# Opening of a transformer kernel: weight scales from Gram products on TensorE, and ScalarE clears the diagonal

## The diff under test

The sum of squares of a weight is now taken by TensorE: the upper 16 bits of each float32, read as bfloat16 with a step of two, are multiplied with themselves, 128 columns at a time, and accumulated in one 128 x 128 product, of which VectorE takes the diagonal and its sum; a product with ones adds up the partitions. These products, the trace and the scale of the next weight stand between the chunks of the present one. All high halves are made on ScalarE. ScalarE clears the block-diagonal operand by copies with a scale of zero. The gathers of the second and third tile wait for the first half of q's weight. The second tile's transposes stand behind step 0's scores, and the last weight (b) is split within step 0. A constant of scaling is changed with the scales. Names of removed and new semaphores and the split of `expert_weights` into its high and its low half are left out here.

```diff
-QKV_DOWN = 2.0 ** -21
+QKV_DOWN = 2.0 ** -16
...
-        ps_norm = (ps_a[:, D:2 * D], ps_t[:, :])
+        ps_norm = [(ps_a[:, b:b + P], ps_a[:, b + HALF:b + HALF + 1]) for b in (D, 0, D, 0)]
...
-            for i in range(3):
+            gather(0)
+            pool.wait_ge(S["wq0_in"], 16)
+            for i in range(1, 3):
                 gather(i)
             rstd(0, "stat1", mv1, rs1, "rstd1")
-            rstd(1, "stat1", mv1, rs1, "rstd1")
-            pool.wait_ge(S["experts"], 1)
-            g.memset(diag_words, 0.0).then_inc(S["diag0"], 1)
-            pool.wait_ge(S["diag0"], 1)
             pool.wait_ge(S["gather2"], 16)
+            pool.wait_ge(S["diag0"], 4)
             pool.wait_ge(S["q_lo"], 1)
             for r in range(G):
                 q = slice(32 * r, 32 * r + 32)
                 g.tensor_copy(diag[q, 1, :, q], q_lo[q, :].rearrange("p (t b) -> p t b", b=32)).then_inc(S["dq_lo"], 1)
                 pool.wait_ge(S["dq_lo"], r + 1)
+
+            rstd(1, "stat1", mv1, rs1, "rstd1")
...
+            def trace_weight(name):
+
+                n = "qkvb".index(name)
+                dve.wait_ge(S["gram"], 2 * n + 2)
+                link(v.tensor_tensor(on_diag, ps_norm[n][0], ident, ALU.mult))
+                v.tensor_reduce(traces[:, n:n + 1], on_diag, AX.X, ALU.add).then_inc(S["traced"], 1)
+                dve.wait_ge(S["traced"], n + 1)
+
             def scale_weight(name):
 
                 n = "qkvb".index(name)
-                peaks(n + 1, NQ)
                 gb = gmax[:, n:n + 1].bitcast(I32)
-                link(v.tensor_reduce(gmax[:, n:n + 1], ps_norm[n == 3][:, HALF:HALF + NQ], AX.X, ALU.max))
+                dve.wait_ge(S["spread"], n + 2)
+                v.tensor_copy(gmax[:, n:n + 1], ps_norm[n][1]).then_inc(S["summed"], 1)
+                dve.wait_ge(S["summed"], n + 1)
                 link(v.tensor_scalar(gb, gb, EXP_MASK, None, ALU.bitwise_and))
                 link(v.tensor_scalar(gb, gb, 0.5, float(127 << 22), ALU.mult, ALU.add))
                 if n < 3:
...
                     ins = v.tensor_scalar(fac[:, 5:6], down[:, 3:4], 1 / X_SCALE, None, ALU.mult)
                 ins.then_inc(S["scale"], 1)
 
-            def weight_lo(name):
+            def weight_lo(name, chunks):
 
                 n = "qkvb".index(name)
-                done = sum(len(ACT_CHUNKS[m]) for m in "qkvb"[:n])
-                for k in range(KC):
-                    if k in ACT_CHUNKS[name]:
-                        done += 1
-                        dve.wait_ge(S["whi"], done)
-                    else:
-                        n_dve[0] += 1
-                        dve.wait_ge(S["wlo"], KC * n + k - SHIFT + 1)
-                        v.tensor_scalar(wsplit[name][:, k, 0, :], stage(KC * n + k), up[:, n:n + 1], None, ALU.mult)                            .then_inc(S["whd"], 1)
-                        dve.wait_ge(S["whd"], n_dve[0])
+                for k in chunks:
+                    dve.wait_ge(S["whi"], KC * n + k + 1)
                     v.scalar_tensor_tensor(wsplit[name][:, k, 1, :], stage(KC * n + k), up[:, n:n + 1],
                                            wsplit[name][:, k, 0, :], ALU.mult, ALU.subtract).then_inc(S["wlo"], 1)
...
             peaks(0, 6)
-            link(v.tensor_copy(gmax[:, 4:10], ps_norm[0][:, HALF:HALF + 6]))
-            first_norm(0, 0, "gather0", 16)
-            norm_apply(0, 0, mv1, rs1, "rstd1", "xn1")
+            link(v.tensor_copy(gmax[:, 4:10], ps_a[:, D + HALF:D + HALF + 6]))
             dve.wait_ge(S["al_in"], 16)
             coefficients()
-            expert_weights()
+            dve.sem_inc(S["coefs"], 1)
+            expert_hi()
+            first_norm(0, 0, "gather0", 16)
+            expert_lo()
             dve.sem_inc(S["experts"], 1)
+            norm_apply(0, 0, mv1, rs1, "rstd1", "xn1")
+            trace_weight("q")
+            scale_weight("q")
             split_lo(0, x1T, "x1_hi", "x1_lo")
-            first_norm(1, 1, "gather1", 16)
-            norm_apply(1, 1, mv1, rs1, "rstd1", "xn1")
-            scale_weight("q")
-            weight_lo("q")
+            weight_lo("q", range(0, 5))
+            trace_weight("k")
+            weight_lo("q", range(5, 7))
+            scale_weight("k")
+            weight_lo("q", range(7, KC))
+            weight_lo("k", range(0, 2))
             evac(0, 0)
             evac(0, 1)
-            dve.wait_ge(S["scale"], 1)
             add_bias(0, 0)
-            scale_weight("k")
-            weight_lo("k")
+            weight_lo("k", range(2, 5))
+            trace_weight("v")
+            weight_lo("k", range(5, 7))
+            scale_weight("v")
+            weight_lo("k", range(7, KC))
             low_q(0)
-            scale_weight("v")
+            weight_lo("v", range(0, 2))
             evac(0, 2)
             evac(0, 3)
-            dve.wait_ge(S["scale"], 2)
             add_bias(0, 1)
-            weight_lo("v")
+            weight_lo("v", range(2, 5))
+            trace_weight("b")
             dve.wait_ge(S["k_hi"], 1)
             v.tensor_tensor(kT2[:, 1, :], kvT, kT2[:, 0, :], ALU.subtract).then_inc(S["k_lo"], 1)
+            weight_lo("v", range(5, 7))
+            scale_weight("b")
+            weight_lo("v", range(7, KC))
+            first_norm(1, 1, "gather1", 16)
             dve.wait_ge(S["k_lo"], 1)
             evac(0, 4)
+            norm_apply(1, 1, mv1, rs1, "rstd1", "xn1")
             evac(0, 5)
-            dve.wait_ge(S["scale"], 3)
             add_bias(0, 2)
-            split_lo(1, x1T, "x1_hi", "x1_lo")
-            low_v(0)
-            scale_weight("b")
 
             back = 1.0 / (X_SCALE * QKV_DOWN)
             link(v.scalar_tensor_tensor(fac[:, 3:4], down[:, 0:1], back * back * HD ** -0.5, down[:, 1:2],
...
             link(v.tensor_scalar(fac[:, 6:7], down[:, 4:5], 1 / X_SCALE, None, ALU.mult))
             link(v.scalar_tensor_tensor(fac[:, 7:8], down[:, 5:6], 2.0, up[:, 3:4], ALU.mult, ALU.mult))
             link(v.tensor_tensor(fac[:, 7:8], fac[:, 7:8], down[:, 6:7], ALU.mult))
-            weight_lo("b")
+            split_lo(1, x1T, "x1_hi", "x1_lo")
...
                     shifted_scores(j)
+                    if first:
+                        low_v(j)
                     row_sums(j)
 
+                if first:
+                    weight_lo("b", range(KC // 2))
                 if more:
                     evac(j + 1, 0)
+                if first:
+                    weight_lo("b", range(KC // 2, KC))
+                    dve.wait_ge(S["wlo"], 4 * KC)
...
-            def sum_squares(name, halves=(0, 1)):
-
-                n = "qkvb".index(name)
-                for h in halves:
-                    act.wait_ge(S[f"w{name}{h}_in"], 16)
-                    for k in (2 * h, 2 * h + 1):
-                        if NQ * n + k > 0:
-                            act.wait_ge(S["sumsq"], NQ * n + k)
-                        a.activation(dump, stage(KC * n + 2 * k, 2), ACT.Square, accum_out=ssq[:, n, k:k + 1])                            .then_inc(S["sumsq"], 1)
-
-            def weight_hi(name):
+            def weight_hi(name, chunks=range(KC)):
...
+            def clear(k, src):
+
+                a.activation(diag_words[:, D * k:D * (k + 1)], src, ACT.Copy, scale=0.0).then_inc(S["diag0"], 1)
+
+            act.wait_ge(S["lora_in"], 16)
+            act.wait_ge(S["coefs"], 1)
+            clear(3, lb_in)
+            clear(2, lb_in)
+            act.wait_ge(S["experts"], 1)
+            clear(0, lb_in)
+            act.wait_ge(S["diag0"], 3)
+            clear(1, lb_in)
             hi_of(0, x1T, "x1t_ps", "x1_hi")
-            sum_squares("q")
             weight_hi("q")
-            sum_squares("k")
             weight_hi("k")
             high_q(0)
-            act.wait_ge(S["diag0"], 1)
-            place_q_hi(0)
-            sum_squares("v")
+            act.wait_ge(S["diag0"], 4)
+            act.wait_ge(S["q_hi"], 1)
+            place(0, d_hi, "dq_hi", range(2))
+            weight_hi("v", range(KC // 2))
             act.wait_ge(S["biased"], 2)
             a.activation(kT2[:, 0, :], kvT, ACT.Copy).then_inc(S["k_hi"], 1)
-            weight_hi("v")
-            sum_squares("b")
+            weight_hi("v", range(KC // 2, KC - 1))
+            place(0, d_hi, "dq_hi", range(2, G))
+            weight_hi("v", range(KC - 1, KC))
             hi_of(1, x1T, "x1t_ps", "x1_hi", 6)
             high_v(0)
-            weight_hi("b")
...
                 place_v_lo(j, (0,))
+                if isinstance(j, int) and j == 0:
+                    place_v_lo(j, (1, 2, 3))
+                    weight_hi("b")
                 act.wait_ge(S["pT_d"], j + 1)
                 a.activation(pT2[:, 0, :], pT, ACT.Copy).then_inc(S["p_hi"], 1)
                 if last:
                     copy_hidden(j - 1, ps_hs2)
-                place_v_lo(j, (1, 2, 3))
+                if not (isinstance(j, int) and j == 0):
```

(86 more changed lines are left out.)

## What the kernel has to compute

```python
h = 2 * Re(sum_n C * A^t)                 # state-space kernel, 64 x 64 rows of 1024
h = concatenate([h, text_embedding(ids)]) # 64 x 32 gathered rows of 1024: 6144 rows in all
xn = layernorm(h)
q, k, v = (xn @ w.T + b for w, b in ...)  # three 1024 x 1024 weights, 32 heads of 32
# attention stands between the heads of one and the same row: 32 x 32 scores per row
h = h + softmax(q @ k.T / sqrt(32)) @ v
y = layernorm(h)
h = h + y @ W_base.T + moe_lora(y)        # fourth weight; 8 experts of rank 8, top 2
```

## Baseline

| | us |
|---|---|
| median of three runs (2505.61 to 2507.82) | 2506.98 |
| the profiled execution, and its span | 2506.09, 2504.3 |
| TensorE busy (matmul) | 2410.1 (96%) |
| VectorE busy | 1865.5 (74%) |
| ScalarE busy | 1427.0 (57%) |
| GpSimd busy | 638.3 (25%) |

### One profiled run, no edit

One profiled execution on the slowest core, in us unless ns is written; L12 is line 12 of the kernel. 1 busy time (PEld: TensorE's weight loads), 2 busy tenths in 40 slices (PEclk: granted clock), 3 DMA queues, 4 the chain that ended last, 5 costly groups with the idle time before them and its releaser, 6 DMA issues.

```text
span 2504.3 us, 44646 instructions
## 1 busy us (share of the span) xinstructions
PE 2410.1 (96%) x18052; PEld 1259.6 (50%) x18052; DVE 1865.5 (74%) x2724; ACT 1427.0 (57%) x1584; POOL 638.3 (25%) x700
## 2 busy tenths in 40 slices
PE   3689999999999999999999999999999999999996
PEld 1245555555555555555555555555555555555553
DVE  6677777777777777777777777777777777777775
ACT  4756666665545554555455555555555556554653
POOL 1014544541102322232223222322232223222200
PEclk9799999999999999999999999999999999999998
DMA  7000000001000000000000000000000000000000
GB/s 310 1 18 22 21 35 30 22 22 38 17 20 29 16 12 12 20 15 12 12 20 13 14 12 20 12 15 12 20 12 15 12 20 12 15 12 20 9 9 18
DMA packets 21781, 60.71 MB, mean 24 GB/s; under 512 B 2928, under 2 KB 11248, under 8 KB 20720
## 3 DMA queue, kind: packets, MB, share of 16 engines
q1 hardware_dynamic: 19440, 51.89, 5.4%
q0 software_dynamic: 2304, 8.39, 1.0%
HBM read 32.75 MB, written 27.53 MB: 24 GB/s over the span
## 4 chain that ended last, share of the span: by engine, by line
PE 85%; DVE 6%; issue 6%; ACT 2%; POOL 1%; DMA 1%; DVEq 0%; POOLq 0%; ACTq 0%
PE pj L1007 70%; PE ps_a L1015 4%; PE ps_t L1001 3%; PE ps_t L993 2%; PE ps_a L1016 2%; PE pj L1139 2%; PE ps_a L1118 1%; DVE area L595 1%; DVE area L514 1%; DVE stat L494 1%; ACT area L816 1%; DMA area<-in_table,idx_all 0%; POOL area L401 0%; DVE area L519 0%; DVE area L715 0%
## 5 line engine op out<-in xcount | busy, mean ns | idle before, releaser
L1007 PE MATMUL pj<-area 128*128 128x512 f16 x9216 | 2035.8, 381 | 25.1 <-DVE area L595 17.0
L1007 PEld LDWEIGHTS pj<-area 128*128 128x128 f16 x9216 | 891.9, 98 | 1083.7 <-issue 45.0
L401 POOL TENSOR_TENSOR area<-area,smax 128x1024 f32<-128x1024 f32 x48 | 91.9, 1914 | 1294.6 <-DVE smax L676 1294.6
L868 ACT ACTIVATE area<-d_hi 32x1024 f16<-32x1024 f16 x384 | 403.2, 1050 | 7.2
L868 ACT ACTIVATE area<-area 32x1024 f16<-32x1024 f16 x380 | 400.6, 1054 | 9.3
L514 DVE STREAM_TRANSPOSE area<-pj 128x512 f32<-128x512 f32 x288 | 307.0, 1068 | 48.0 <-PE pj L1007 47.9
L519 DVE SCALAR_TENSOR_TENSOR area<-area,biasT 128x1024 f32<-128x1024 f32 x144 | 203.9, 1416 | 5.2
L655 DVE SCALAR_TENSOR_TENSOR area<-pj,fac,area 128x512 f32<-128x512 f32 x96 | 67.7, 746 | 164.9 <-PE pj L1139 164.7
L932 ACT ACTIVATE hsT<-ps_a 128x128 f16<-128x128 f16 x47 | 13.0, 278 | 306.4 <-PE ps_a L1134 306.4
L1015 PEld LDWEIGHTS ps_a<-area 128*128 128x128 f16 x3072 | 177.6, 96 | 14.5 <-issue 4.5
L1015 PE MATMUL ps_a<-area 128*128 128x64 f16 x3072 | 182.7, 190 | 1.4 <-issue 1.4
(11 more groups left out here) (178 smaller groups left out, 2229.3 us busy)
## 6 DMA issues: line engine op xcount, KB each, us to landing
out_rows<-area SPq DMA_DIRECT2D x48, 512.0 KB, 2.6
area<-in_wq SPq DMA_DIRECT2D x2, 2048.0 KB, 12.7
area<-in_wk SPq DMA_DIRECT2D x2, 2048.0 KB, 23.7
area<-in_wv SPq DMA_DIRECT2D x2, 2048.0 KB, 33.4
area<-in_wb SPq DMA_DIRECT2D x2, 2048.0 KB, 42.2
area<-in_craw SPq DMA_DIRECT2D x32, 128.0 KB, 2.1
power_tables<-area SPq DMA_DIRECT2D x8, 288.0 KB, 2.1
area<-power_tables SPq DMA_DIRECT2D x32, 72.0 KB, 1.9
```

Source lines behind the costliest of these rows:

```text
L401: g.tensor_tensor(out=p3, in0=p3, in1=srec[:, :, None].broadcast_to([P, 32, 32]), op=ALU.mult) .then_inc(S["pnorm"], 1)
L868: a.activation(diag[q, part, :, q], src[q, :].rearrange("p (t b) -> p t b", b=32), ACT.Copy)\
L1007: ins = t.matmul(dst, xT[:, x, k, :], w[:, k, y, HALF * half:HALF * (half + 1)], start=(k == 0 and a == 0), stop=(stop and k == KC - 1 and ...
```

## Expected

TensorE was taken to bound the kernel once it runs without gaps, from about 134 us, so reaching that state earlier counts. Sum: 2507 - 12 (first product) - 14 (to the evacuation) + 1 (lost afterwards) = 2482 us, range 2472 to 2492.

## On the chip

New time over old: 0.9914, so faster.

The changed kernel takes 2485.61 us (median of 4 runs, 2483.43 to 2486.43) against 2507.34 us before (4 runs, 2505.61 to 2507.82): 21.7 us less. The ratio is 0.9914, with a 95% interval of 0.9902 to 0.9926, so the kernel is faster by about 0.9%.

The account below looks back on a forecast made before the run.

Parts of the forecast that it names:

- The time, 2482 us within 2472 to 2492: Whole kernel: 2507 - 12 - 14 + 1 = 2482 us; faster by over 0.2% given 0.94.
- TensorE waits in the opening for scales and low halves: Opening: TensorE busy 13.72 us of 30.40, later 14.12 of 24.00, waiting for what VectorE and ScalarE make in one order.
- the time of a later step stays as it is: Once TensorE runs without gaps, from about 134 us on, a tile step costs 48 us and the change leaves it alone.
- The first product at about 30 us, 12 us gained: Front: with Gram products the q scale is ready near 26 us, first product about 30 us instead of 41.80; gain 12.
- The departure of the second tile's normalization: Ahead of the first product: this normalization, 3.97 us beside GpSimd's clearing, leaves that path.
- Removed: the squares, behind which TensorE waited 18.8 us and VectorE 11.74: Opening: squares leave ScalarE; TensorE had waited 18.8 us behind them in three places, VectorE 11.74 us in one.
- From the first product to the evacuation 77 us instead of 91: First product to the evacuation at 132.83 us: 91 us before, 77 expected, 14 less.
- the idle time of 2 us a weight: VectorE idles some 2 us per weight, as each scale waits for a total behind five product chunks and 64 Gram products.
- VectorE's wait for ScalarE ahead of b's low halves, put at 5 us: ScalarE places v's low part ahead of b's high halves: about 5 us of waiting.
- gaining 5 there and costing perhaps 2 after it: Four of b's eight low halves (9.98 us for eight) move behind the evacuation: 5 us gained before it, perhaps 2 lost after.
- What was lost afterwards, put at 1 us: Behind the first evacuation: 1 us lost, set against the gains of 12 and 14 us.
- The way to a slower kernel, Gram products of 0.28 us each: Between products on TensorE: 256 Gram products cost 71 us, some 20 hidden in gaps; about 2532 us; slower given 0.03.

## Review

### Why the time was right and the reasons only in part

**The main cause of the gain is the order of the work.** The change takes 21.7 us off, from 2507.34 to 2485.61. In one kernel the sums, the scale and the high halves of the next weight stood between the low halves of the present one as in the change, but the squares were back on ScalarE, the memset on GpSimd, the second tile's normalization in front and the last weight's split ahead of step 0. It took 2490.39 us: 17.2 us less than the kernel before, timed alongside. Before, a weight's squares stood on ScalarE behind all high halves of the weight ahead of it, and its scale on VectorE behind all low halves of that weight. For v it looks like this in the trace before, on ScalarE (start, us, engine, line): the last high halves of k, the placing of q's high part, the first and the last of v's four squares.

```profile
67.23 2.35 ACT L825 ACTIVATE area<-area,up 128x1024 f16<-128x1024 f32 x2 [0.16 <-DVE area L595]
...
70.61 4.29 ACT L868 ACTIVATE area<-d_hi 32x1024 f16<-32x1024 f16 x4
74.93 1.91 ACT L816 ACTIVATE area<-area 128x2048 bf16<-128x2048 f32 x1
...
81.09 1.91 ACT L816 ACTIVATE area<-area 128x2048 bf16<-128x2048 f32 x1
```

VectorE had nothing left from 72.0 us on and stood still for 11.74 us, until v's sums had come through TensorE. In the kernel with the order alone, v's squares stand between k's high halves and run beside VectorE's low halves:

```profile
55.47 1.13 ACT L836 ACTIVATE area<-area,up 128x1024 f16<-128x1024 f32 x1
56.51 1.89 ACT L827 ACTIVATE area<-area 128x2048 bf16<-128x2048 f32 x1
```

VectorE's idle time up to the first evacuation of tile 1 falls there from 34.75 to 19.89 us. Of these 14.9 us, 10.5 fall behind the first product. The other 4.4 fall ahead of it, where the coefficients now stand in front of the first normalization and fill a wait of 3.9 us for the gathered rows. So order is meant in the wide sense; how the 17.2 us divide between the places of the scales, this front part and the three high halves that ScalarE took over (2.2 us) is not measured in time.

**The time, 2482 us within 2472 to 2492.** It came out at 2485.61. TensorE waits in the opening for scales and low halves, and the time of a later step stays as it is; both were forecast, and both hold, with 2373.75 us from the evacuation to the end against 2371.56. In the traces the forecast gains of 12 and 14 us and the loss of 1 came out as 12.2, 13.1 and 2.2.

**The first product at about 30 us, 12 us gained.** It starts at 29.56 us instead of 41.80. This step holds as to size, but little of it needs Gram products: with the squares on ScalarE it starts at 30.81 us. The departure of the second tile's normalization, which was forecast, is a part: with it put back in front the first product starts at 34.19 us, and the whole took 2487.28 us. Clearing on GpSimd puts it at 33.80 us. With these two and the squares all back it starts at 37.21 us, still 4.6 us earlier than before; VectorE's idle time ahead of it is 4.4 us less there. The prediction did not name that part.

**"Removed: the squares, behind which TensorE waited 18.8 us and VectorE 11.74".** This is the step that failed. The prediction gave the vanished waits to the engine that was relieved. With only the squares back on ScalarE the kernel took 2487.18 us, so 19.6 of 21.7 us stay; with Gram products in the old order it took 2504.26 us against 2506.81, a gain of 2.5 us. There the total over the partitions stood behind the products in TensorE's program, and VectorE waited 15.1 us for totals. It was the place of the squares, more than their cost on ScalarE, that made the gap.

**From the first product to the evacuation 77 us instead of 91.** It was 77.9 us (107.45 - 29.56) instead of 90.9, but by luck in part, since the terms named for it give 83: 91, less 11.7 for the long wait, 2.2 for three high halves and 5 for b's low halves, plus 6 for idle time at three weights and 5 for ScalarE. The busy times by window, before and after (window, length, TensorE, weight load, VectorE, ScalarE, GpSimd, granted clock, share and rate of DMA):

```profile
41.80:132.74 90.94, 56.04 (x276) 24.90 (x276) 66.04 (x94) 68.18 (x66) 4.13 (x4) 0.80 0.09 40
...
29.56:107.45 77.89, 59.98 (x430) 32.48 (x430) 62.63 (x90) 49.32 (x46) 9.48 (x7) 0.93 0.27 114
```

Two things were left out, and they work against each other. VectorE is busy only 3.4 us less and not 7.2, as the second tile's normalization moves into this stretch and the diagonals are new. And the short waits of the old order went too: of 24.90 us idle (90.94 - 66.04) 13.2 were not the long wait, and of 15.26 us now only about 2 are none of the three new waits. Of the sizes that were named, the idle time of 2 us a weight was 2.5 (5.8 us for Gram products ahead of the traces of k, v and b and 1.7 for the totals of k and v), and VectorE's wait for ScalarE ahead of b's low halves, put at 5 us, was 5.81.

**The last weight within step 0: "gaining 5 there and costing perhaps 2 after it".** The gain of 5 and the wait of 5 for ScalarE, which the prediction adds up as two terms, are the same microseconds, so its own terms leave a loss of 2. With the last weight split ahead of step 0 again, and three of v's four low parts placed behind the softmax's high half, the kernel took 2480.28 us (2507.55 before, timed alongside): 5.5 us better than with the move, by the differences to before. The trace of it shows the evacuation at 107.63 us against 107.45, with no wait for ScalarE, and the softmax's low half 3.55 us earlier. So this part of the change costs time. The traces show 2.9 of the 5.5 us; the rest lies between the executions.

**What was lost afterwards, put at 1 us,** was 2.2 us in the two traces, and 1.3 of it had come by the start of the 48 products that follow (11.45 us behind the evacuation instead of 10.16). On TensorE, before and after:

```profile
133.84 7.47 PE L1007 MATMUL pj<-area 128*128 128x512 f16 x24 [8.04 <-DVE area L514]
...
142.90 10.52 PE L1007 MATMUL pj<-area 128*128 128x512 f16 x48
...
108.56 8.30 PE L1032 MATMUL pj<-area 128*128 128x512 f16 x24 [6.22 <-DVE area L513]
...
118.90 10.52 PE L1032 MATMUL pj<-area 128*128 128x512 f16 x48
```

Before, the softmax's low half was done at 138.5 us, while the 24 products still ran until 141.3. Now four low halves of b, 4.91 us, stand ahead of it, and it is done at 116.9 us, no earlier than the products. These took 0.8 us longer as well. Where the other 0.9 us went is open.

**The way to a slower kernel, Gram products of 0.28 us each,** did not come. Two groups of 32 in the timeline of the changed kernel, columns as before:

```profile
25.60 3.45 PE L1072 MATMUL ps_a<-area 128*128 128x128 bf16 x32
...
73.10 2.00 PE L1072 MATMUL ps_a<-area 128*128 128x128 bf16 x32
```

That is 108 ns each at a granted clock of 0.53, so nearly all at 1.2 GHz, and 62.5 ns at 1.00, which is 2.4 GHz. The latter is 4.0 us a weight, against the estimate of 3.5. The Trainium skill, "TensorE: Matmul & The Clock Gate", section "Wait — 56ns, not 53.3ns?", states 106.7 and 55.6 ns from one start to the next for 128 columns. This trace agrees at the lower clock and lies 7 ns above at the full one.

**The clearing on ScalarE** keeps the first normalization at 0.81 us; beside GpSimd's memset it takes 3.98. The Trainium skill, "GPSIMD Engine Reference", section "1. Specifications", says that GpSimd shares its interfaces to the memory with VectorE and contends with it in a two-port mode or with two inputs there. The trace agrees that the two hinder each other; which of the two cases this is, no run here shows. In time it was worth little: 2486.6 us with the memset back, 1.0 us more, which is within the spread of the runs.

What stays open is how the rest divides between the Gram products, the clearing and the normalization. Undone one by one, they cost 2.1, 1.5 and 2.2 us by the differences to before, each near the spread of the runs. Together with the last weight's move (5.5 back) they would leave 21.7 - 5.8 + 5.5 = 21.4 us; the kernel with all four undone gains 17.2. So 4 us belong to no part alone.

### What to carry to other kernels

A wait that ends with another engine's instruction is no proof that this engine has too much to do: look first at what stands ahead of that instruction in the engine's program, and try the same work at an earlier place before giving it to another engine. When work moves past a point of the critical path, check whether the same move makes that path wait for another engine, as VectorE waited 5.81 us for the last weight's high halves here; a gain and a wait of equal size are then one number. Small parts of a change do not add up here, so the one thing to measure by itself is the part that is thought to be the cause.

### What was not expected of the hardware

Behind two idle stretches TensorE's products were slower, so a late start cost it more than its length. With the second normalization in front, TensorE idled 4.50 us, and the next twelve products took 4.90 us at a granted clock of 0.54; in the changed kernel they took 2.75 us behind 0.51 us idle, at 1.00. The same after the evacuation in the changed kernel: 6.22 us idle, then a granted clock of 0.50 from 108.56 to 113.30 us, and 24 products in 8.30 us. How much of this reaches the time of the kernel is not shown.

The clock column does not explain all: 32 Gram products at 13.72 us took 3.59 us, or 112 ns each, in a window whose granted clock reads 1.00, as long as those that read 0.53 later. Whether the record of the clock begins only later, or something else held them, no run here tells.
